# A graph-network kernel: ScalarE copies the next group's turned features ahead of its row transfers

## Chip, cores and metric

The kernel runs on one core of one Trainium2 chip. The metric is the device time of one execution in microseconds (us). The engines are TensorE (PE in the profile, its weight loads PEld), VectorE (DVE), ScalarE (ACT), GpSimd (POOL) and SyncE (SP).

## The reference

Two layers of a graph network over 6250 nodes of 128 features and 200,000 edges (src, dst), the edges sorted by dst:

```
h = relu(layernorm(x));  x = x + GCN(h)                     # two graph convolutions, 64 hidden
h = relu(layernorm(x))
w   = silu(edge_attr @ We1 + be1) @ We2 + be2               # per edge: 64 -> 128 -> 128
m   = w * (h[src] @ Wlin)                                   # per edge
agg = segment_sum(m, dst)                                   # per node
x   = x + h + silu(agg @ Wn1 + bn1) @ Wn2 + bn2
```

The change lies in the middle three lines, the edge stage.

## The kernel before

The first stages make a table lin_table = h @ Wlin in device memory, 128 floats a node. The edge stage then takes the 200,000 edges in 196 groups of 1024 (eight tiles of 128). Groups go in turns of four (RING = 4, ITERS = 49), with four slots for the features and for the gathered rows. Each engine has its own program, written out by hand; semaphores are its only ties to the others. Per group g:

- SyncE loads 256 KB of edge features into a slot (load_ea, L473). It waits for ea_turned: TensorE must have turned what was in the slot before.
- GpSimd gathers the rows of lin_table that the group's source indices name, one indirect transfer a tile (L544): eight for a group, seven for the last group of each turn. It waits for the indices (lin.idx_ready) and, since it writes over the slot of g - 4, for the messages of that group.
- The tile left out, the last one of the fourth group, comes in another way: 128 single rows of 512 bytes per turn, each a transfer of its own whose address is a register (fetch_rows; the register load is L386, the transfers are L390). SyncE issues 72 of them a turn, 18 a group, behind its feature load; ScalarE 56, 14 a group. They land in one of two buffers, a turn ahead of their use.
- TensorE, in this order: layer2(g) (L1550, L1554), layer1(g + 1) (L1543), turn_ea(g + 2) (L1535), group_sums(g - 1) (L1571). turn_ea transposes the features into the PSUM bank pd; layer1 multiplies them from ea_t in SBUF into pa; layer2 multiplies act_t into pb.
- ScalarE carries the results between these: the copy of the turned features pd -> ea_t (L786), two Silus pa -> act_t (L791), its 14 row transfers, and the copy of the indices for group g + 4 (after_gather, L666), for which it waits until the rows of group g have been gathered.
- VectorE multiplies pb with the gathered rows into messages (L1202, L1204, L1208), makes the one-hot matrices (L1212) and adds the group's sums to agg (L1225).

There is one ea_t and one bank pd. The copy waits for the transposes (ea_turned) and for layer 1 to have read ea_t (hid_mm); layer 1 and the next transposes wait for the copy (ea_out). In the order of before, ScalarE's work of one round is: copy of the features of group g + 1, its two Silus (which wait for layer 1 of these features), 14 row transfers, index copy. The layer-1 products of g + 1 can't start before that copy.

The program of ScalarE for one turn of four groups, in which edge_act is the copy, the Silus and the transfers:

```python
for s in range(RING):
    edge_act(it * RING + (s + 1), None if par is None else (it + 1, par, s))
    after_gather(lin, it, s, 1 if s == RING - 1 else 0)
```

Of the kernel before, what the change touches and what calls it, by code (L numbers as in the profile page):

```python
# [31 lines left out]
G = -(-N_EDGES // GE)  # L32
RING = 4
ITERS = G // RING
# [18 lines left out]
SP_ROWS = 72  # L53
ACT_ROWS = P - SP_ROWS
# [11 lines left out]
def gnn_kernel(nc, x, src, dst, edge_attr, W1, b1, W2, b2, We1, be1, We2, be2, Wlin, Wn1, bn1, Wn2, bn2, out):  # L66
    ctx = ExitStack()
    with ctx:
# [3 lines left out]
        def sem(name):  # L72
            return ctx.enter_context(nc.semaphore(name))
# [54 lines left out]
        def part(mem, at, n, dt=fp32):  # L128

            v = mem[:, at:at + n]  # L130
            return v if dt is fp32 else v.bitcast(dt)
# [61 lines left out]
        act_list = part(tmsg_f, 0, PICKS * ACT_ROWS, int32)[0:1, :].rearrange("a (k r) -> a k r", r=ACT_ROWS)  # L193
# [144 lines left out]
        act_rows_in = [sem(f"act_rows_in{i}") for i in range(2)]  # L338
# [9 lines left out]
        msg_ready = sem("msg_ready")  # L348


        passed = sem("passed")
# [30 lines left out]
        def fetch_rows(eng, table, k, par, chunk, first, here, rows_in):  # L382

            nth = next(row_names)
            regs = [eng.alloc_register(f"row{nth}_{n}") for n in range(here)]
            eng.load(regs, table[:, bass.ds(k - 1, 1), chunk * here:(chunk + 1) * here].rearrange("a k r -> a (k r)"))  # L386
            for n in range(here):
                row = first + chunk * here + n
                at = eng.snap(regs[n], donate=True, min_val=0, max_val=(NB * P - 1) * ROW_BYTES)
                eng.dma_start(aside[par][row:row + 1, :].bitcast(uint8), lin_bytes[:, bass.ds(at, ROW_BYTES)]).then_inc(rows_in[par], 16)  # L390
            for reg in regs:
                eng.free_register(reg)
# [205 lines left out]
        def _(act):  # L598
# [69 lines left out]
            def first_idx(ps):  # L668
                for s in range(RING):
                    next_idx(ps, s, s)  # L670

            def after_gather(ps, it, s, less=0):

                act.wait_ge(ps.gathered[s], it * (16 * (U - less)) + 16 * U)
                next_idx(ps, (it + 1) * RING + s, s)
# [104 lines left out]
            batch_steps(BATCHES, 1)  # L780


            def edge_act(g, rows=None):
                act.wait_ge(ea_turned, g + 1)
                act.wait_ge(hid_mm, g * 2)
                act.activation(ea_t[:, :], pd[:, :], ACT.Copy).then_inc(ea_out, 1)  # L786
                for h in range(2):
                    act.wait_ge(hid_mm, g * 2 + (h + 1))
                    if not isinstance(g, int) or g > 0:
                        act.wait_ge(w_mm, g * 2 + (h - 1))  # L790
                    act.activation(act_t[:, h, :], pa[:, h, :], ACT.Silu, bias=be1_col[:, :]).then_inc(hid_act, 1)  # L791
                if rows is not None:
                    if rows[2] == 0 and not isinstance(rows[0], int):
                        act.wait_ge(msg_ready, (rows[0] - 1) * (2 * RING))
                        act.sem_inc(passed, 1)
                    fetch_rows(act, act_list, rows[0], rows[1], rows[2], SP_ROWS, ACT_ROWS // RING, act_rows_in)

            first_idx(lin)
            edge_act(0)
            act.wait_ge(lists_in, 32)  # L800
            act.activation(act_list, act_list, ACT.Copy, scale=float(ROW_BYTES)).then_inc(lists_ready, 1)
            act.activation(sp_list, sp_list, ACT.Copy, scale=float(ROW_BYTES)).then_inc(lists_ready, 1)
# [2 lines left out]

            def act_turn(it, par=None):
                for s in range(RING):
                    edge_act(it * RING + (s + 1), None if par is None else (it + 1, par, s))
                    after_gather(lin, it, s, 1 if s == RING - 1 else 0)
            act_turn(0, 1)  # L810
            with act.Fori(0, PICKS // 2) as i:
                act_turn(i * 2 + 1, 0)
                act_turn(i * 2 + 2, 1)
            act_turn(PICKS)
            for s in range(RING - 1):
                edge_act((ITERS - 1) * RING + s + 1)


            def mlp_silu(k, n):
# [831 lines left out]
```

## Time and profile before

| | |
|---|---|
| median of 3 runs | 4159.28 us (4157.11 to 4165.47) |
| profiled execution | 4164.23 us |
| its span, first to last instruction | 4162.5 us |
| mean granted TensorE clock | 0.832 of full speed |
| busy share of the span | PE 74%, PEld 54%, DVE 50%, POOL 35%, ACT 23% |
| ScalarE's row transfers | 2632 |
| SyncE's row transfers | 3384 |
| gathers of GpSimd | 1516 |

The edge stage runs from about 1520 us to the end. All times within the profile are counted from the start of the span. Busy time doesn't hold the work of an engine's queue: register loads, waits and the issuing of transfers stand under ACTq and SPq. "issue" as a releaser means that nothing the profile shows was waited for, and "remote" that the releaser isn't known.

### The profile page before, as it was taken

The numbers are of one execution on the slowest core, as the hardware profiler recorded it, in microseconds if no ns is written. First come the engines' busy times: TensorE is split into PE (matmuls) and PEld (weight loads), VectorE is DVE, ScalarE is ACT, GpSimd is POOL, SyncE is SP. The second block draws the span as 40 slices with busy tenths as digits, with TensorE's granted clock in tenths as the row PEclk, the third lists the DMA queues.
The fourth block names the chain that finished last, engine by engine and source line by source line (L and its number), as shares of the span: only waits on it lengthen the run. The fifth ranks groups of instructions, "written<-read, shape, count | busy, mean of one in ns | idle before, by whom it ended". The sixth has DMA issues, their size and how long they took to land.

```text
span 4162.5 us, 82895 instructions
## 1 busy us (share of the span) xinstructions
PE 3076.9 (74%) x19882; PEld 2241.6 (54%) x19883; DVE 2097.4 (50%) x4806; ACT 960.4 (23%) x2058; POOL 1445.0 (35%) x1549
## 2 busy tenths in 40 slices
PE   6979999999988966666666666666666666666667
PEld 5633567777768954444444444444444444444445
DVE  8999999999984432233323333333223333322333
ACT  4101244566641121111111111111111111111111
POOL 0000000000000034555555555555555555555552
PEclk8989999999998977777777777777777777777778
DMA  2000111222237942222222222222222222222222
GB/s 52 0 0 32 47 78 78 95 114 114 116 139 286 348 148 54 61 60 60 58 57 60 61 61 60 60 60 57 60 61 60 60 60 60 58 60 61 60 57 56
DMA packets 289446, 325.50 MB, mean 78 GB/s; under 512 B 236303, under 2 KB 249640, under 8 KB 276606
## 3 DMA queue, kind: packets, MB, share of 16 engines
q1 hardware_dynamic: 234382, 218.90, 15.9%
q0 software_dynamic: 49504, 102.66, 8.6%
q14 instruction: 277, 2.27, 0.2%
q10 hardware_dynamic: 5264, 1.36, 0.1%
q8 instruction: 19, 0.31, 0.0%
HBM read 237.69 MB, written 85.09 MB: 78 GB/s over the span
## 4 chain that ended last, share of the span: by engine, by line
PE 40%; issue 25%; ACTq 23%; DVE 4%; ACT 3%; SPq 2%; another core or an unknown queue 1%; DVEq 1%; DMA 0%; POOL 0%; POOLq 0%
ACTq L390 18%; PE pa L1543 8%; PE pb L1395 8%; PE pa L1395 7%; PE pc L1389 5%; PE pd L1389 5%; ACTq L386 4%; PE pd L1353 2%; ACT shared L786 2%; SPq L390 2%; PE pf L1355 1%; PE pb L1554 1%; PE pc L1571 1%; PE pb L1480 1%
## 5 line engine op out<-in xcount | busy, mean ns | idle before, releaser
L544 POOL DMA_INDIRECT shared<-lin_table,idx x1516 | 1430.1, 943 | 1160.1 <-ACT idx L666 494.2
L1543 PE MATMUL pa<-shared,we_sb 64*128 64x512 f32 x784 | 387.1, 1080 | 920.4 <-ACT shared L786 818.9
L1543 PEld LDWEIGHTS pa<-shared,we_sb 64*128 64x128 f32 x784 | 93.1, 288 | 959.2 <-ACT shared L786 852.9
L573 POOL DMA_DIRECT2D lin_table<-c x12 | 9.2, 770 | 1499.0 <-issue 1308.7
L1225 DVE TENSOR_TENSOR agg<-agg,pf 128x128 f32 x98 | 28.3, 289 | 869.4 <-remote 837.6
L1554 PE MATMUL pb<-we_sb,shared 128*128 128x128 f32 x3136 | 463.1, 291 | 2.8 <-ACT shared L791 1.6
L1554 PEld LDWEIGHTS pb<-we_sb,shared 128*128 128x128 f32 x3136 | 387.3, 194 | 93.6 <-issue 90.0
L666 ACT ACTIVATE idx<-idx_all 128x8 int32 (+1 forms) x196 | 40.5, 208 | 1661.2 <-issue 1661.2
L1030 DVE TENSOR_SCALAR shared<-col_h,shared 128x784 bf16<-128x784 f16 x1092 | 404.3, 419 | 5.0 <-issue 4.3
L1225 DVE TENSOR_TENSOR agg<-agg,pc 128x128 f32 x98 | 28.3, 288 | 729.1 <-remote 721.7
L791 ACT ACTIVATE shared<-pa,be_col 128x512 f32<-128x512 f32 x392 | 247.9, 683 | 482.2 <-PE pa L1543 385.2
L1208 DVE TENSOR_TENSOR shared<-pb,shared 128x512 f32<-128x512 f32 x345 | 224.0, 684 | 213.6 <-issue 83.4
L1395 PE MATMUL pb<-shared,c 128*128 128x392 bf16 x1568 | 304.0, 329 | 1.7 <-DVE shared L1030 1.0
L1571 PE MATMUL pc<-shared 128*128 128x128 f32 x1568 | 277.9, 350 | 17.1 <-issue 13.3
L1535 PEld LDWEIGHTS pd<-ident,shared 128*128 128x128 f32 x784 | 136.7, 212 | 283.1 <-issue 283.1
L1571 PEld LDWEIGHTS pc<-shared 128*128 128x128 f32 x1568 | 275.9, 272 | 19.4 <-issue 16.9
L1571 PEld LDWEIGHTS pf<-shared 128*128 128x128 f32 x1568 | 277.0, 273 | 2.8 <-DVE shared L1212 2.1
L1571 PE MATMUL pf<-shared 128*128 128x128 f32 x1568 | 276.0, 350 | 1.9 <-DVE shared L1212 1.9
L1389 PE MATMUL pc<-table_sb,shared 128*128 128x192 bf16 x2450 | 237.1, 248 | 33.7 <-DVE table_sb L975 33.1
L1389 PEld LDWEIGHTS pc<-table_sb,shared 128*128 128x128 bf16 x2450 | 226.2, 142 | 48.3 <-issue 34.1
L1212 DVE TENSOR_TENSOR shared<-pe_iota,dl_f 128x1024 f32<-128x1024 f32 x196 | 240.1, 1225 | 6.7
L1212 DVE TENSOR_TENSOR shared<-pe_iota,dst_f 128x1024 f32<-128x1024 f32 x196 | 238.1, 1215 | 0.0
(238 smaller groups left out, 4273.0 us busy)
## 6 DMA issues: line engine op xcount, KB each, us to landing
adjacency<-shared SPq DMA_DIRECT2D x49, 1568.0 KB, 5.6
shared<-adjacency SPq DMA_DIRECT2D x49, 1568.0 KB, 8.4
table_sb<-lin_table SPq DMA_DIRECT2D x3384, 0.5 KB
shared<-in_edge_attr_dram SPq DMA_DIRECT2D x195, 256.0 KB
table_sb<-lin_table ACTq DMA_DIRECT2D x2632, 0.5 KB
shared<-lin_table,idx POOLq DMA_INDIRECT x1516
lin_table<-c POOLq DMA_DIRECT2D x12, 256.0 KB, 7.1
out_dram<-xr SPq DMA_DIRECT2D x12, 256.0 KB
```

The lines of the kernel that those rows point to most:

```text
L386: eng.load(regs, table[:, bass.ds(k - 1, 1), chunk * here:(chunk + 1) * here].rearrange("a k r -> a (k r)"))
L390: eng.dma_start(aside[par][row:row + 1, :].bitcast(uint8), lin_bytes[:, bass.ds(at, ROW_BYTES)]).then_inc(rows_in[par], 16)
L544: pool.indirect_dma_start(out=dest(s, j), out_offset=None, in_=table, in_offset=bass.IndirectOffsetOnAxis(ap=idx[:, s, j:j + 1], axis=0)). ...
L791: act.activation(act_t[:, h, :], pa[:, h, :], ACT.Silu, bias=be1_col[:, :]).then_inc(hid_act, 1)
L1030: return dve.tensor_scalar(to, col_h[:, :], keys[i][:, ahead:KC][:, bass.ds(tile, 1)], float(-WC * w), ALU.subtract, ALU.is_equal)
L1208: dve.tensor_tensor(msgs[s % 2][:, h, :, :], pb[:, h, :].rearrange("p (i f) -> p i f", f=F), rows[:, h, :, :], ALU.mult).then_inc(msg_read ...
L1212: return dve.tensor_tensor(to[:, :, :], iota_ps.rearrange("p (a d) -> p a d", a=1).to_broadcast([P, U, P]), bc(offsets, P), ALU.is_equal)
L1389: last = pe.matmul(bank[:, 0:TW], by_source[:, h, :], table_sb[:, h, :], start=(h == 0), stop=(h == NB - 1))
L1395: last = pe.matmul(ps[:, h, 0:WC // 2], lo, col[:, h * WC // 2:(h + 1) * WC // 2], start=first, stop=end)
L1543: pe.matmul(pa[:, h, :], we1_sb[half, :], ea_t[half, :], start=True, stop=True).then_inc(hid_mm, 1)
L1554: last = pe.matmul(pb[:, h, i * F:(i + 1) * F], act_t[:, h, i * P:(i + 1) * P], we2_sb[:, :], start=False, stop=(i == 3))
L1571: last = pe.matmul(lin_sums[s % 2], msgs[s % 2][:, h, i, :], hot_f[s % 2][:, 2 * i + h, :], start=(h == 0 and i == 0), stop=(h == 1 and i ...
```

## The change

edge_act is taken apart into three functions, and ScalarE's order becomes: two Silus of group g + 1, copy of the features of group g + 2, 14 row transfers, index copy. The features of group 1 are copied once ahead of the loop. The waits are the same as before, each with its instruction; the copy of group g + 2 so waits for turn_ea(g + 2) of the same round of TensorE. The orders of the other engines are as they were.

```diff
-            def edge_act(g, rows=None):
+            def features(g):
                 act.wait_ge(ea_turned, g + 1)
                 act.wait_ge(hid_mm, g * 2)
                 act.activation(ea_t[:, :], pd[:, :], ACT.Copy).then_inc(ea_out, 1)
+
+            def silus(g):
                 for h in range(2):
                     act.wait_ge(hid_mm, g * 2 + (h + 1))
                     if not isinstance(g, int) or g > 0:
                         act.wait_ge(w_mm, g * 2 + (h - 1))
                     act.activation(act_t[:, h, :], pa[:, h, :], ACT.Silu, bias=be1_col[:, :]).then_inc(hid_act, 1)
-                if rows is not None:
-                    if rows[2] == 0 and not isinstance(rows[0], int):
-                        act.wait_ge(msg_ready, (rows[0] - 1) * (2 * RING))
-                        act.sem_inc(passed, 1)
-                    fetch_rows(act, act_list, rows[0], rows[1], rows[2], SP_ROWS, ACT_ROWS // RING, act_rows_in)
+
+            def source_rows(k, par, s):
+                if s == 0 and not isinstance(k, int):
+                    act.wait_ge(msg_ready, (k - 1) * (2 * RING))
+                    act.sem_inc(passed, 1)
+                fetch_rows(act, act_list, k, par, s, SP_ROWS, ACT_ROWS // RING, act_rows_in)
 
             first_idx(lin)
-            edge_act(0)
+            features(0)
+            silus(0)
+            features(1)
...
             def act_turn(it, par=None):
                 for s in range(RING):
-                    edge_act(it * RING + (s + 1), None if par is None else (it + 1, par, s))
+                    g = it * RING + s
+                    silus(g + 1)
+                    features(g + 2)
+                    if par is not None:
+                        source_rows(it + 1, par, s)
                     after_gather(lin, it, s, 1 if s == RING - 1 else 0)
...
             for s in range(RING - 1):
-                edge_act((ITERS - 1) * RING + s + 1)
+                g = (ITERS - 1) * RING + s
+                silus(g + 1)
+                if g + 2 < G:
+                    features(g + 2)
```

## Rows read from the trace of the kernel before

**Rows 1.** The profile's page: chain by line, one group, one DMA issue.

```profile
ACTq L390 18%; PE pa L1543 8%; PE pb L1395 8%; PE pa L1395 7%; PE pc L1389 5%; PE pd L1389 5%; ACTq L386 4%; PE pd L1353 2%; ACT shared L786 2%; SPq L390 2%; PE pf L1355 1%; PE pb L1554 1%; PE pc L1571 1%; PE pb L1480 1%
...
L1543 PE MATMUL pa<-shared,we_sb 64*128 64x512 f32 x784 | 387.1, 1080 | 920.4 <-ACT shared L786 818.9
...
table_sb<-lin_table ACTq DMA_DIRECT2D x2632, 0.5 KB
```

**Rows 2.** ScalarE's groups, 1600 to 4000 us: count, busy, mean, idle before.

```profile
L791 ACT ACTIVATE shared<-pa,be_col 128x512 f32<-128x512 f32 x362 | 228.8, 683 | 387.8 <-PE pa L1543 344.2 <-issue 43.6
...
L666 ACT ACTIVATE idx<-idx_all 128x8 int32 (+1 forms) x181 | 37.7, 208 | 1589.1 <-issue 1589.1
```

**Rows 3.** ScalarE's timeline, 2590 to 2660 us: start, duration, instruction, count.

```profile
2591.90 0.21 ACT L666 ACTIVATE idx<-idx_all 128x8 int32 x1 [9.21 <-issue]
...
2596.64 7.78 ACTq L390 DMA_DIRECT2D table_sb<-lin_table  x14
2604.53 0.21 ACT L666 ACTIVATE idx<-idx_all 128x8 int32 x1 [8.35 <-issue]
...
2607.54 1.26 ACT L791 ACTIVATE shared<-pa,be_col 128x512 f32<-128x512 f32 x2 [2.24 <-PE pa L1543]
2611.08 7.11 ACTq L390 DMA_DIRECT2D table_sb<-lin_table  x14
2618.42 0.21 ACT L666 ACTIVATE idx<-idx_all 128x8 int32 x1 [9.61 <-issue]
...
2630.38 0.21 ACT L666 ACTIVATE idx<-idx_all 128x8 int32 x1 [7.75 <-issue]
...
2636.91 6.88 ACTq L390 DMA_DIRECT2D table_sb<-lin_table  x14
2643.94 0.21 ACT L666 ACTIVATE idx<-idx_all 128x8 int32 x1 [9.34 <-issue]
...
2648.68 8.27 ACTq L390 DMA_DIRECT2D table_sb<-lin_table  x14
2657.10 0.21 ACT L666 ACTIVATE idx<-idx_all 128x8 int32 x1 [8.89 <-issue]
```

**Rows 4.** GpSimd's timeline, 2590 to 2632 us: first and last gather of two groups.

```profile
2592.99 0.94 POOL L544 DMA_INDIRECT shared<-lin_table,idx  x1 [3.82 <-ACT idx L666]
...
2601.74 0.94 POOL L544 DMA_INDIRECT shared<-lin_table,idx  x1 [0.30 <-issue]
2605.63 0.95 POOL L544 DMA_INDIRECT shared<-lin_table,idx  x1 [2.94 <-ACT idx L666]
...
2614.37 0.94 POOL L544 DMA_INDIRECT shared<-lin_table,idx  x1 [0.30 <-issue]
```

**Rows 5.** The chain in order of time, 2596 to 2619 us: start, duration, what.

```profile
2599.40 0.70 ACTq L390
...
2613.14 0.22 ACTq L390
...
2614.26 0.71 issue
...
2617.09 0.19 ACTq L390
```

**Rows 6.** TensorE's timeline, 2605 to 2609 us: the four transposes.

```profile
2607.36 1.11 PE L1535 MATMUL pd<-ident,shared 128*128 128x128 f32 x4
```

**Rows 7.** SyncE's own waits, whole span: us in total, times, longest.

```profile
SPq L473 <- remote: 46.4, 2, 29.2
...
SPq L473 <- PE pd L1535: 15.9, 11, 11.4
```

**Rows 8.** GpSimd's timeline, 4030 to 4120 us: the runs at the stage's end.

```profile
4051.93 0.94 POOL L544 DMA_INDIRECT shared<-lin_table,idx  x1 [4.49 <-DVE shared L1208]
...
4106.52 0.94 POOL L544 DMA_INDIRECT shared<-lin_table,idx  x1 [11.31 <-DVE shared L1204]
```

**Rows 9.** ScalarE's timeline, 4030 to 4110 us: a Silu's wait.

```profile
4073.35 1.26 ACT L791 ACTIVATE shared<-pa,be_col 128x512 f32<-128x512 f32 x2 [17.68 <-remote]
```

## What I predicted, and why

> **What bounds the kernel now.** I read the page first, then the groups of ScalarE over the edge stage, then its timeline beside GpSimd's, then the chain in order of time.
>
> The page is tempting. TensorE sat idle 920 us ahead of the layer-1 products, 819 us of it put down to ScalarE's copy of the turned features, which is the instruction that the change moves [rows 1]. But the chain that ended last is made of something else: its largest entry by line is ScalarE's queue at L390, the row transfers, with 18% of the span, against 8% for the layer-1 products [rows 1]. So the question is what makes ScalarE reach its index copy (L666) so late; GpSimd waits for that copy.
>
> The groups over 1600 to 4000 us give the period: 181 index copies in 2400 us, 13.26 us a round [rows 2]. The same view gives what the present order costs ScalarE: 387.8 us of idle time ahead of the Silus, 2.14 us a round, which is the wait for the layer-1 products of the features just copied [rows 2].
>
> The timeline of ScalarE shows a round: index copy 2604.53, copy of the features behind it, first Silu 2607.54, 14 transfers from 2611.08, next index copy 2618.42 [rows 3]. GpSimd's timeline shows the other half of the loop: the first gather starts 1.10 us after the index copy (2605.63 after 2604.53), the eighth at 2614.37 [rows 4].
>
> The chain in order of time shows how the two hang together. ScalarE issues a row transfer every 0.30 us (0.21 of the transfer itself, the rest a register move and gaps), until seven are out at 2613.14. Then it goes in steps of 0.70 us in which nothing that the profile shows is waited for, and at 2617.09, 2.7 us after the start of the last gather, it is back at its pace, with four transfers left [rows 4, 5]. The round before has the same picture: eight transfers from 2596.64, then slow from 2599.40 until just ahead of the index copy at 2604.53, which comes 2.8 us after the start of its last gather at 2601.74 [rows 3, 4, 5]. No row names a cause. What the rows support is: while GpSimd gathers there comes a slow stretch, and it ends when the gathers end. So a round is 1.1 us from the index copy to the first gather, 8.74 us to the last one's start, 2.7 us to the end of the slow stretch, and the transfers still left, at 0.30 us each, with some 0.2 us to the index copy. With none left that is 12.7 us: the round from 2591.90 took 12.63. With four left it is 13.9: the round from 2604.53 took 13.89 [rows 3].
>
> **The change, part by part.** Per round nothing is added or removed on ScalarE: one copy, two Silus, 14 transfers, one index copy. The order changes.
>
> *The wait before the Silus goes.* The features of a group are copied a round ahead, so the layer-1 products follow TensorE's layer 2 of the group before without waiting for ScalarE, and they are finished when ScalarE comes to their Silus. The transfers stay behind one copy and two Silus, as before; they start earlier by the wait alone, 2.14 us [rows 2].
>
> *The wait added.* The copy now waits for four transposes that TensorE issues right behind layer 1. Behind that copy, on ScalarE's queue, stand the register load, 14 transfers and the index copy, and for these VectorE's messages and GpSimd's gathers. I cost it at nothing: the transposes take 1.11 us [rows 6] and the two Silus that run meanwhile 1.26 us [rows 3]. In the steady state they were also issued a whole row phase earlier. Should the cover be gone, because TensorE comes late, the wait is bounded by the same 1.11 us.
>
> *TensorE.* Its wait of 819 us ahead of layer 1 moves to ahead of layer 2, which needs the Silus. TensorE is off the loop, so this brings nothing by itself. SyncE's waits for free feature slots end earlier, too; it hardly waits there as it is [rows 7]. The shared feature buffer and the PSUM bank keep one copy each; layer 1 must have read the old features, which it has when its Silus run.
>
> *The price of 2.14 us.* It isn't 2.14 us a round, since the slow stretch ends with the gathers, wherever the transfers start. Lower bound of a gain: in the slow stretch a transfer (a move and the transfer) needs two steps of 0.70 us, 1.4 us [rows 5]; 2.14 us earlier puts 1.5 more of them there, which would have taken 1.5 x 0.30 = 0.46 us after it. Upper bound: two rounds whose transfers start 4.74 us after the index copy take 12.63 and 13.16 us, two with 6.55 and 6.53 us take 13.89 and 13.56 [rows 3]: 0.83 us for 1.80 us, so 0.99 us for 2.14. These rounds differ in more than the start. I take the lower one, because half the rounds already end with hardly a transfer left after the slow stretch (12.63 against 12.7 above) and have little to gain; the other half, at 13.7, can come down by about 1 us. That again makes about 0.5.
>
> *The sum.* 2632 transfers at 14 a round are 188 rounds [rows 1]. 188 x 0.46 = 86 us. The profiled execution took 4164.2 us (its span is 4162.5), so 4078; the median of the runs shown is 4.9 us lower, so 4073. With the upper price it is 188 x 0.99 = 186 us, 3973 us.
>
> **A rule that speaks against it.** SyncE issues the other 18 transfers of a round and the load of the features. It waited at L473 only 62.3 us in 13 waits of the whole stage [rows 7], so its queue is nearly always issuing. The Trainium skill, page "Perfetto Trace Analysis", section "What 'DMA-bound' means", counts a kernel as DMA-bound when an issuing engine's sequencer track is solid with DMA slices. By that rule the stage goes at SyncE's pace and the time would stay at 4159 us, where the sum above gives 4073.
>
> **The rivals.**
>
> *Gathers run together (slower).* If all 14 transfers are out before the slow stretch begins, ScalarE writes the next indices while GpSimd still gathers; GpSimd then goes on without a gap, and so does the slow stretch, in which TensorE's results and SyncE's transfers crawl. The trace has this once: at the end of the stage, where ScalarE has no rows to fetch, 31 gathers in two runs (four groups) took from 4051.93 to 4106.52, 54.6 us, 13.65 us a group [rows 8], and a Silu waited 17.68 us [rows 9]. That is 0.39 us a round more than 13.26; times 188 it is 73 us more, 4232 us. It is decided by where the slow stretch begins. The transfers need 14 x 0.30 = 4.2 us. Started 2.14 us earlier than 3.65 us after the first gather (2596.64 against 2592.99), they would be out by 5.7; the slow stretch began at 6.4 there (2599.40) [rows 4, 5]. That speaks for this rival. Against it: in the other round it began at 7.8 (behind 2613.14, with the first gather at 2605.63) [rows 4, 5], and in both it came behind the seventh or eighth transfer, as if it hung on their number and not on the time; then six are left, and the index copy can't come early.
>
> *SyncE sets the pace (no change).* The round stays 13.26, the time 4159. For it: the 62.3 us. Against it: SyncE's rate isn't fixed, since it crawls in the same slow stretch, and some of its waits in the trace are real waits for a free slot, the longest 11.4 us with a known releaser [rows 7].
>
> *The indices come in the slow stretch (more gain).* If the transfers end within it, GpSimd's idle time shrinks below the 12.7 us above. This is the upper price, 3973 us or less; the floor is eight gathers at 1.25 us, 10 us a round, far below what I expect to be reached.
>
> **How the numbers follow.** Forecast (some 4010 to 4140 us) 0.46; more gain 0.14; no change 0.12; gathers together 0.28. A difference of 0.2%, 8 us, is about what a measurement of this kernel can tell. So faster 0.60, same 0.12, slower 0.28. The likeliest is 4073 us. The range has to reach into both of its neighbours: down to 3950, a little below the upper price, and up to 4235, the price of the gathers run together; about 0.08 lies below and 0.10 above.
>
> **What would show it.** Right: the Silus follow the index copy with no wait for TensorE; the 14 transfers start some 2 us earlier; the wait ahead of L1543 for the copy is gone and one ahead of L1554 has come; rounds of 12.6 to 13.0 us, of which no kind is as long as 13.9. Gathers together: GpSimd runs of 15 or 16 gathers within the stage, and Silus that wait long. SyncE: the same 13.26, and VectorE's messages waiting for rows of SyncE's list. The forecast is wrong above all if the slow stretch isn't set by the gathers' end but by the transfers themselves, since then earlier transfers only bring it earlier.

## The result: slower by 8.5%

| | before | after |
|---|---|---|
| median, measured side by side | 4156.96 us (4151.41 to 4165.47, 8 runs) | 4509.62 us (4503.17 to 4516.79, 8 runs) |
| span of the profiled execution | 4162.5 us | 4504.6 us |
| mean granted TensorE clock | 0.832 | 0.796 |

The ratio is 1.085, 95% interval 1.0838 to 1.0863. Spread over 188 rounds the 352.7 us are 1.88 us a round. I had predicted 4073 us, with 3950 to 4235 as the range. Ratios with an interval, here and below, count the executions within 1.5% of the fastest of their kernel; that matters for one kernel alone, after with 64 to 64 rows, where six of ten count and all ten would give 0.989.

The lower clock doesn't explain the loss: two kernels below that are faster than before ran at a lower clock as well, 0.825 (ratio 0.9781) and 0.816 (0.978, with SyncE's rows left out).

First the page of after, with the lines that answer to [rows 1]: the chain by engine and by line, and two groups (line numbers lie 12 further on: the layer-1 products are now L1555, the first half of a message L1220). Columns of a group: busy, mean ns, then the idle time before it and what ended most of it.

```profile
SPq 42%; PE 28%; issue 24%; DVE 4%; another core or an unknown queue 1%; DVEq 1%; ACT 0%; DMA 0%; POOL 0%; ACTq 0%; POOLq 0%
SPq L390 28%; SPq L386 10%; PE pb L1407 7%; PE pa L1407 7%; PE pc L1401 4%; PE pd L1401 4%; SPq L473 3%; PE pd L1365 2%; PE pf L1367 1%; DVE shared L1042 1%; PE pb L1492 1%; DVE loop L1042 1%; SPq L487 1%; DVEq L1042 0%
...
L1220 DVE TENSOR_TENSOR shared<-pb,shared 128x512 f32<-128x512 f32 x345 | 233.0, 688 | 1610.5 <-DMA table_sb<-lin_table 1282.7
...
L1555 PE MATMUL pa<-shared,we_sb 64*128 64x512 f32 x784 | 324.7, 914 | 8.4 <-ACT shared L786 5.9
```

The 920 us ahead of the layer-1 products are gone, down to 8.4. The chain has changed hands: in place of ScalarE's queue (L390 with 18%) stands SyncE's (SPq), 28% for its row transfers and 10% for its register loads. And VectorE's messages now wait 1283 us for row transfers to land, where the whole trace of before has 62.4 us of such waits.

The groups of ScalarE over 1600 to 4000 us, which answer to [rows 2]:

```profile
L793 ACT ACTIVATE shared<-pa,be_col 128x512 f32<-128x512 f32 x318 | 207.5, 685 | 459.3 <-PE pa L1555 254.2 <-issue 185.4 <-remote 19.5
L786 ACT ACTIVATE shared<-pd 128x512 f32<-128x512 f32 x158 | 94.4, 597 | 273.4 <-remote 236.8 <-issue 36.4
L666 ACT ACTIVATE idx<-idx_all 128x8 int32 (+1 forms) x159 | 33.1, 208 | 1352.5 <-issue 1352.5
```

159 index copies in 2400 us are 15.09 us a round, where there were 181 and 13.26. How a round got longer is seen in ScalarE's timeline, 2590 to 2660 us, which answers to [rows 3]:

```profile
2602.46 0.21 ACT L666 ACTIVATE idx<-idx_all 128x8 int32 x1 [11.27 <-issue]
2602.63 1.27 ACT L793 ACTIVATE shared<-pa,be_col 128x512 f32<-128x512 f32 x2
2603.79 0.60 ACT L786 ACTIVATE shared<-pd 128x512 f32<-128x512 f32 x1
2604.52 8.38 ACTq L390 DMA_DIRECT2D table_sb<-lin_table  x14
2612.29 0.21 ACT L666 ACTIVATE idx<-idx_all 128x8 int32 x1 [7.91 <-issue]
...
2622.88 0.60 ACT L786 ACTIVATE shared<-pd 128x512 f32<-128x512 f32 x1 [6.38 <-remote]
2626.24 4.50 ACTq L390 DMA_DIRECT2D table_sb<-lin_table  x14
2630.96 0.21 ACT L666 ACTIVATE idx<-idx_all 128x8 int32 x1 [7.48 <-issue]
```

At 2602.63 the change does what it was meant to do: the Silus follow the index copy at once, and the 14 transfers start 2.06 us behind it in place of 4.74 to 6.55. The next index copy is therefore at 2612.29, while the eighth gather of the group is just starting. Not every round is like that: the next 14 transfers start 13.95 us behind their index copy (2626.24 after 2612.29). Over 1600 to 4000 us they start 8.4 us behind it on average, where before it was 6.0, and the Silus wait 459.3 us in all, more than the 387.8 of [rows 2]. GpSimd's timeline (it answers to [rows 4]) shows what comes of the early index copy: sixteen gathers in one run, the first of the first group, the last of the second, and then a gap of 10 us:

```profile
2603.55 0.95 POOL L544 DMA_INDIRECT shared<-lin_table,idx  x1 [3.79 <-ACT idx L666]
...
2622.31 0.95 POOL L544 DMA_INDIRECT shared<-lin_table,idx  x1 [0.30 <-issue]
2633.30 0.95 POOL L544 DMA_INDIRECT shared<-lin_table,idx  x1 [10.05 <-DVE shared L1216]
```

Over the whole stage the runs go 7, 8, 16 in nearly every turn (44 runs of 16); before they went 7, 8, 8, 8. The chain of waits over 1600 to 4000 us says for whom the others stand still meanwhile (columns: total us, times, longest):

```profile
DVE shared L1220 <- DMA table_sb<-lin_table: 1076.0, 39, 29.6
...
PE pb L1562 <- DVE shared L1220: 780.8, 39, 21.4
...
POOL shared L544 <- DVE shared L1216: 387.8, 38, 12.3
...
ACT shared L786 <- remote: 236.8, 64, 7.1
```

Once a turn VectorE waits some 27 us for the rows fetched aside, TensorE waits 20 us for VectorE, GpSimd 10 for its messages, and ScalarE's copy 6 in all (the row names no releaser; by the program it is TensorE). These waits point at one source, SyncE's list of rows; without SyncE's rows, below, the first two are gone. SyncE's timeline in after, and then in the kernel before, each for one turn:

```profile
2598.63 8.49 SPq L390 DMA_DIRECT2D table_sb<-lin_table  x18
...
2612.64 16.80 SPq L390 DMA_DIRECT2D table_sb<-lin_table  x18
2629.73 0.40 SPq L473 DMA_DIRECT2D shared<-in_edge_attr_dram  x1
2631.95 11.27 SPq L390 DMA_DIRECT2D table_sb<-lin_table  x18
...
2647.88 6.07 SPq L390 DMA_DIRECT2D table_sb<-lin_table  x18
...
2658.70 0.70 SPq L390 DMA_DIRECT2D table_sb<-lin_table  x1
```

```profile
2598.28 9.32 SPq L390 DMA_DIRECT2D table_sb<-lin_table  x18
...
2610.11 10.52 SPq L390 DMA_DIRECT2D table_sb<-lin_table  x18
...
2625.38 8.36 SPq L390 DMA_DIRECT2D table_sb<-lin_table  x18
...
2637.36 9.73 SPq L390 DMA_DIRECT2D table_sb<-lin_table  x18
...
2651.62 3.37 SPq L390 DMA_DIRECT2D table_sb<-lin_table  x4
```

SyncE's turn took 53.34 us and takes 60.07. Of the 6.7 us more, the 72 transfers take 4.7 (42.63 against 37.93), the register loads and feature loads between them 2.0. Over 1600 to 4000 us a set of 18 takes 10.7 us on average, before 9.2, and the register loads did not get longer (2.1 us on average, before 2.3). Of the set of 16.80 us the first eight transfers take 13.6, until 2626.26, which is 4.0 us after the start of the last of the sixteen gathers; the other ten take 3.2. SyncE waits for nobody: in 1600 to 4000 us the trace of after has no wait of its queue at all, and that of before has this one:

```profile
SPq L473 <- PE pd L1535: 4.5, 10, 0.7
```

### The profile page after: what moved, and what is told of

Read it like the earlier page. It is cut to its first block, busy times and chain, and to the rows that moved or that the text cites. A ratio compares the mean times of both kernels' runs of the same rounds, so it can differ in the third digit from the quotient of the medians.

```text
span 4504.6 us, 82941 instructions
## 1 busy us (share of the span) xinstructions
PE 3064.6 (68%) x19882; PEld 2224.7 (49%) x19883; DVE 2104.4 (47%) x4806; ACT 964.7 (21%) x2058; POOL 1448.8 (32%) x1549
## 4 chain that ended last, share of the span: by engine, by line
SPq 42%; PE 28%; issue 24%; DVE 4%; another core or an unknown queue 1%; DVEq 1%; ACT 0%; DMA 0%; POOL 0%; ACTq 0%; POOLq 0%
SPq L390 28%; SPq L386 10%; PE pb L1407 7%; PE pa L1407 7%; PE pc L1401 4%; PE pd L1401 4%; SPq L473 3%; PE pd L1365 2%; PE pf L1367 1%; DVE shared L1042 1%; PE pb L1492 1%; DVE loop L1042 1%; SPq L487 1%; DVEq L1042 0%
## 5 line engine op out<-in xcount | busy, mean ns | idle before, releaser
L1220 DVE TENSOR_TENSOR shared<-pb,shared 128x512 f32<-128x512 f32 x345 | 233.0, 688 | 1610.5 <-DMA table_sb<-lin_table 1282.7
L1566 PE MATMUL pb<-we_sb,shared 128*128 128x128 f32 x3136 | 684.2, 385 | 333.0 <-ACT shared L793 320.4
L1562 PE MATMUL pb<-be_parts,ones 3*128 3x512 bf16 x392 | 187.9, 479 | 933.5 <-DVE shared L1220 932.0
L1566 PEld LDWEIGHTS pb<-we_sb,shared 128*128 128x128 f32 x3136 | 582.3, 277 | 467.2 <-ACT shared L793 350.6
L1562 PEld LDWEIGHTS pb<-be_parts,ones 3*128 3x128 bf16 x392 | 36.8, 94 | 995.9 <-issue 969.7
L1555 PE MATMUL pa<-shared,we_sb 64*128 64x512 f32 x784 | 324.7, 914 | 8.4 <-ACT shared L786 5.9
L1401 PE MATMUL pd<-table_sb,shared 128*128 128x192 bf16 x2352 | 225.4, 246 | 0.0
L697 ACT ACTIVATE shared<-pa 128x784 bf16<-128x784 f32 x196 | 161.2, 823 | 286.3 <-PE pa L1407 286.3
L1401 PEld LDWEIGHTS pd<-table_sb,shared 128*128 128x128 bf16 x2352 | 215.7, 142 | 12.9
L697 ACT ACTIVATE shared<-pb 128x784 bf16<-128x784 f32 x196 | 161.5, 824 | 268.9 <-PE pb L1407 268.9
L1583 PE MATMUL pf<-shared 128*128 128x128 f32 x1568 | 207.3, 288 | 14.2 <-issue 12.3
```

The costliest lines, as they stand in the source:

```text
L697: act.activation(adj[i][:, w * WC:(w + 1) * WC].rearrange("p (h c) -> p h c", h=2), win_ps[w % 2][:, :, 0:WC // 2], ACT.Copy, accum_out=co ...
L1220: dve.tensor_tensor(msgs[s % 2][:, h, :, :], pb[:, h, :].rearrange("p (i f) -> p i f", f=F), rows[:, h, :, :], ALU.mult).then_inc(msg_read ...
L1401: last = pe.matmul(bank[:, 0:TW], by_source[:, h, :], table_sb[:, h, :], start=(h == 0), stop=(h == NB - 1))
L1555: pe.matmul(pa[:, h, :], we1_sb[half, :], ea_t[half, :], start=True, stop=True).then_inc(hid_mm, 1)
L1566: last = pe.matmul(pb[:, h, i * F:(i + 1) * F], act_t[:, h, i * P:(i + 1) * P], we2_sb[:, :], start=False, stop=(i == 3))
```

## Experiments

Theory A: the gathers that run together cost the time. Theory B: SyncE's queue sets the pace. Theory C: the wait that the change adds ahead of the copy costs it. Theory D came up on the way: the time of SyncE's register loads. Ratios are to the kernel before on the same chip, with their 95% intervals.

**The gathers held apart.** ScalarE waits, ahead of its index copy, until the gathers of the group before have landed.

```diff
                         source_rows(it + 1, par, s)
+                    if s == 0:
+                        act.wait_ge(lin.gathered[RING - 1], it * (16 * ASIDE) + 16 * U)
+                    else:
+                        act.wait_ge(lin.gathered[s - 1], it * (16 * U) + 2 * (16 * U))
                     after_gather(lin, it, s, 1 if s == RING - 1 else 0)
```

> The changed kernel, and ScalarE copies the next indices only when all gathers of the group ahead of it have landed, so that two groups' gathers can't run together. Theory A (the gathers run together, the slow stretch gets longer, and SyncE, which issues its transfers in it, falls behind and sets the pace): back to the time before or under it, 4050 to 4160 us, and VectorE's waits for rows (1283 us in the changed kernel) fall under 300 us. Theory B (SyncE's queue sets the pace whether gathers run together or not, since TensorE asks for its rows earlier): no help, 4450 us or more.

Measured: 4327.28 us, 1.032 (1.0302 to 1.0339). No run of sixteen is left in GpSimd's timeline. More than half of the loss is gone (5.3 of 8.5 points, 220 us, 1.17 us a round), and 0.73 us a round stays. That lies between the two expectations. The page's chain and the waits over 1600 to 4000 us say where:

```profile
SPq 41%; PE 30%; issue 23%; DVE 4%; DVEq 1%; another core or an unknown queue 1%; DMA 0%; ACT 0%; POOL 0%; ACTq 0%; POOLq 0%
...
DVE shared L1224 <- DMA table_sb<-lin_table: 780.1, 32, 28.6
```

SyncE's rows still come late. A is a part, not the whole.

**SyncE's rows left out**, from the kernel after and from the one before. The 72 transfers a turn and VectorE's wait for them are gone.

```diff
-                    if par is not None:
-                        fetch_rows(sp, sp_list, it - 1, par, s, 0, SP_ROWS // RING, sp_rows_in)
...
-                    dve.wait_ge(sp_rows_in[par], before_it * (16 * SP_ROWS) + 16 * SP_ROWS)
...
```

> The changed kernel without SyncE's row transfers and without VectorE's wait for them (72 of the 128 rows of the tile left out of the gathers are not fetched, so their messages are made from what lies in the buffer). Theories A and B, in which SyncE's queue sets the pace: well under the time before, 4000 us or less. Theory C (gathers that run together slow all engines down by themselves, SyncE is only one of them): still slower than before, 4250 us or more.

> The kernel before, also without SyncE's row transfers and VectorE's wait for them. If SyncE's queue is no limit in the kernel before (the loop over ScalarE and GpSimd is): 4130 to 4160 us, as before. If it is a limit there too: under 4100 us.

Measured: after without them 4100.42 us, 0.978 (0.9748 to 0.9813); before without them 4073.78 us, 0.9717 (0.9694 to 0.9739). The first lies between the expectations, the second meets the one by which SyncE was a limit before as well. The two lie 0.6 points apart, though after still has 44 runs of sixteen gathers: where no rows of SyncE can come late, gathers that run together cost little (1.1 points, by the same kernel with the hold at the end of this section). SyncE now waits for free slots, in before (over 1600 to 4000 us):

```profile
SPq L473 <- PE pd L1530: 1972.6, 165, 15.5
```

That is 10.5 us for each of the 188 index copies of that stretch. Leaving SyncE's transfers out is worth 2.8%: they held the kernel before up as well, if less. That need not have been by SyncE's pace. ScalarE's 14 transfers take 6.6 us a round on average there, before 7.1, and this makes 0.5 of the 0.6 us a round.

**ScalarE's rows left out, gathers held apart.** This leaves SyncE's queue beside the gathers alone.

```diff
-                    if par is not None:
-                        source_rows(it + 1, par, s)
...
-                    dve.wait_ge(act_rows_in[par], before_it * (16 * ACT_ROWS) + 16 * ACT_ROWS)
...
```

> The changed kernel with ScalarE held until the gathers of the group before have landed, and without ScalarE's 56 row transfers a turn (those 56 edges of the tile fetched aside are wrong). With ScalarE's rows it had a ratio of 1.032, and SyncE's 18 transfers took 9 to 11 us a round. If SyncE's crawl hangs on ScalarE's transfers being in flight at the same time: SyncE's 18 transfers take 7 us or less, and the time falls below 4050 us. If it hangs on the gathers alone: they still take 9 us or more, and SyncE still sets the pace, about 4250 us or more.

Measured: 4158.36 us in a single run, beside 4157.48. The time lies between the two expectations. The 18 transfers take 6.75 to 11.29 us, 9.7 on average, as they do with ScalarE's rows (9.7): this crawl hangs on the gathers. SyncE has 42% of the chain, and a turn takes 53.78 us (2604.35 to 2658.13):

```profile
2604.35 11.29 SPq L390 DMA_DIRECT2D table_sb<-lin_table  x18
...
2620.39 10.48 SPq L390 DMA_DIRECT2D table_sb<-lin_table  x18
...
2633.54 10.27 SPq L390 DMA_DIRECT2D table_sb<-lin_table  x18
...
2648.50 6.75 SPq L390 DMA_DIRECT2D table_sb<-lin_table  x18
2655.91 0.40 SPq L473 DMA_DIRECT2D shared<-in_edge_attr_dram  x1
2658.13 1.88 SPq L390 DMA_DIRECT2D table_sb<-lin_table  x6
```

This is the number that my reading of the kernel before lacked: with no row transfers of ScalarE beside it and no wait of its own, SyncE's queue needs as long a round as the kernel before took (181 index copies in 1600 to 4000 us in both, 13.26 us). It had nothing to give. Set against the run with the hold alone (1.032), it also says that ScalarE's transfers, where the change puts them, cost SyncE 3.2%, the 0.73 us a round that the hold had left. On average this time lies not within the sets of 18 but between them: from the last transfer of a set to the next register load it is 2.1 us with ScalarE's rows and 1.0 without.

**Two transfers of a round moved from SyncE to ScalarE**: 64 rows each in place of 72 and 56. First on the kernel after, then as a control on the one before.

```diff
-SP_ROWS = 72
+SP_ROWS = 64
```

> The changed kernel with 64 rows of each turn fetched by SyncE and 64 by ScalarE, in place of 72 and 56: two transfers a round move from SyncE's queue to ScalarE's. Theories A and B: SyncE's turn gets shorter by eight transfers of 0.32 to 1.4 us, 2.6 to 11 us of 60.6, so 4020 to 4390 us; with ScalarE's rows longer, gathers also run together less. Theory C: within 1% of the changed kernel, 4465 to 4555 us.

> The kernel before, with the rows split 64 to 64: SyncE issues 16 a round in place of 18, ScalarE 16 in place of 14. Theory B (SyncE's queue also set the pace of the kernel before, nearly): faster than before, ratio 0.97 to 0.99, and the share of SyncE's queue in the chain goes down. My prediction's loop (ScalarE and GpSimd set the pace before): two more transfers a round on ScalarE at 0.30 us, 0.6 us a round, times 188 rounds 113 us: ratio about 1.027. If it comes out as the changed kernel with 64 to 64 did (0.985), the order of ScalarE's work is worth nothing once SyncE is relieved; if it is above 0.995, the change of order is worth something there.

Measured: after with 64 to 64 rows 4142.73 us (4098.0 to 4182.16, 10 runs), 0.9845 (0.9816 to 0.9874): one constant turns the loss of 8.5% into a gain. These 10 points are not the two transfers alone, since SyncE's register loads get shorter with 16 addresses as well (below). Before with 64 to 64 4204.94 us, 1.0117 (1.0101 to 1.0133): slower. There SyncE waits 312.9 us in 150 waits for free slots, and the chain is ScalarE's:

```profile
PE 40%; ACTq 30%; issue 21%; DVE 4%; ACT 3%; DVEq 1%; another core or an unknown queue 1%; DMA 0%; SPq 0%; POOL 0%; POOLq 0%
```

So ScalarE's loop did bound the kernel before, as I had it, with SyncE's queue right beside it. In this pair the change of order is worth 1.0117 to 0.9845, 113 us or 0.60 us a round, though SyncE is relieved and not out of the way: in the changed kernel its queue still has 35% of the chain and no wait in 1600 to 4000 us.

A further step, 56 rows for SyncE and 72 for ScalarE (the two address lists in each other's place):

```diff
-SP_ROWS = 72
+SP_ROWS = 56
```

> The changed kernel with 56 rows for SyncE (14 a round) and 72 for ScalarE (18 a round), the two lists in each other's place in SBUF. Theory B (SyncE's queue sets the pace): SyncE is relieved by two more transfers, but ScalarE now has 18, so the bound passes to ScalarE's loop: ratio 0.98 to 1.02. If SyncE were still far the slower one, it would go on falling, to about 0.97. Theory A: no gathers run together, and the time rises with ScalarE's rows, 2 x 0.30 us a round above the 64 to 64 kernel: about 1.01.

Measured: 4294.68 us, 1.0335 (1.032 to 1.0351). That is above all that was expected. ScalarE's queue has the most of the chain, 33%. It is 4.9 points more than with 64 to 64, 1.1 us a round, where two transfers at 0.30 us make 0.6. ScalarE's register load has grown as well, from 1.20 to 2.83 us in the median; the next runs show what that hangs on.

**Register loads.** In the 64-to-64 kernel SyncE's load of 16 addresses took far less than that of 18 in after. Each row: shortest, median and longest ns; the first is of after, the second of after with 64 to 64 rows. (In the kernel before the median was 1.95 us: the change did not make these loads longer.)

```profile
L386 SPq TENSOR_LOAD <-table_sb x188: 16/1684/3864, 1576.8 to 4433.8; - x188
```

```profile
L386 SPq TENSOR_LOAD <-table_sb x188: 4/702/1419, 1585.1 to 4040.3; - x188
```

So the 64-to-64 kernel with SyncE's list one word (4 bytes) further on:

```diff
-        sp_list = part(table_w, 2 * F, PICKS * SP_ROWS, int32)
+        sp_list = part(table_w, 2 * F + 1, PICKS * SP_ROWS, int32)
```

> The changed kernel with 64 to 64 rows, which had a ratio of 0.985 and whose SyncE loads its 16 addresses in a median of 0.70 us. Here SyncE's list lies one word (4 bytes) further on, so that no load of 16 words starts at a multiple of 64 bytes; all counts are the same. Theory D (a register load of words that cross such a border goes in many more steps, and this, not the two transfers less, is what relieved SyncE): SyncE's load goes to about 1.5 to 2 us, and the ratio to 1.02 to 1.06. Theory B with the number of transfers alone (18 to 16 a round): nothing changes, 0.98 to 0.99.

Measured: 4418.72 us, 1.053 (1.0497 to 1.0563).

```profile
L386 SPq TENSOR_LOAD <-table_sb x188: 1337/3437/3484, 1584.5 to 4344.4; - x188
```

The same 16 words take 3.44 us in the median in place of 0.70, longer than expected, and the kernel loses 6.9 points, 1.5 us a round. That the place of the words alone costs this is shown; part of it comes by way of gathers that run together, 20 runs of 15 or 16 where the kernel with 64 to 64 rows has 5. The reverse, the kernel after with 72 rows whose 18 addresses come as 16 aligned words and 2 from a list of their own, without and with the hold:

```diff
...
-            eng.load(regs, table[:, bass.ds(k - 1, 1), chunk * here:(chunk + 1) * here].rearrange("a k r -> a (k r)"))
+                eng.load(regs[0:16], table[:, bass.ds(k - 1, 1), chunk * 16:(chunk + 1) * 16].rearrange("a k r -> a (k r)"))
+                eng.load(regs[16:18], rest[:, bass.ds(k - 1, 1), chunk * 2:(chunk + 1) * 2].rearrange("a k r -> a (k r)"))
...
```

> The changed kernel with its 72 to 56 rows, but SyncE's 18 addresses of a group come by two register loads, 16 words from a multiple of 64 bytes and 2 words from a list of their own. Theory D (the load of 18 words is what makes SyncE late): SyncE gets some 1 us a round back, 188 us, and with it fewer gathers run together: ratio 1.085 down to 0.99 to 1.04. Theory B with the transfers alone: ratio 1.07 to 1.10.

> The same, and ScalarE held before its index copy until the gathers of the group before have landed, so that no two groups' gathers can run together. If gathers run together (1.085 to 1.032 when they are held apart) and SyncE's load are the two causes and add up: ratio 0.98 to 1.00, faster than the kernel before. If a third cause is left (SyncE's 18 transfers in the slow stretch): it stays at 1.01 to 1.03.

Measured: 4487.04 us, 1.0695 (1.0676 to 1.0714), and with the hold 4270.86 us, 1.0174 (1.0155 to 1.0193). The two loads take 1.14 and 0.48 us in the median, which looks like little against 1.68. But the loads of after go from 0.02 to 3.86 us, and their average is 2.1 us a round against 1.4 for the two: 0.7 us saved, of which 1.5 points, 0.33 us, come back either way. In the first of the two runs SyncE's 18 transfers took 11.8 us a round in place of 10.7. The expectation for theory D was missed. The hold and the loads together don't bring the kernel to the time of before, as the sum of two causes should have; the second expectation, a third cause in SyncE's 18 transfers, is the one met, for the time; the cause itself is argued.

**The copy behind the transfers.**

```diff
                     silus(g + 1)
-                    features(g + 2)
                     if par is not None:
                         source_rows(it + 1, par, s)
+                    features(g + 2)
```

> The changed kernel with 72 to 56 rows as it was, but ScalarE's copy of the next group's turned features moved behind its 14 row transfers, ahead of the index copy: its transfers no longer wait for TensorE's transposes. Theory C (the wait that the change adds ahead of the transfers, 284 us over 1600 to 4400 us of the changed kernel, is the loss): the loss goes down to some 4230 us, ratio 1.02. Theories A and B (gathers run together, SyncE's queue crawls): ScalarE's transfers start still earlier, so the gathers still run together and the ratio stays at 1.06 to 1.10.

Measured: 4180.6 us, 1.0057 (1.0039 to 1.0075), nearer to C than to A and B. But the run doesn't tell them apart, since the edit brings the old wait back: the Silus again come one round of TensorE behind the copy (1600 to 4000 us),

```profile
L793 ACT ACTIVATE shared<-pa,be_col 128x512 f32<-128x512 f32 x359 | 227.1, 684 | 385.0 <-issue 198.5 <-PE pa L1555 186.5
```

385.0 us of idle time where the kernel before had 387.8 [rows 2]. It is nearly the order of before, with the index copy between the copy and the Silus, at nearly the time of before. What it does show: with ScalarE's transfers held back by that wait, gathers run together no more often than before, and SyncE's queue is in step again (63.4 us of waits). Against C speak other runs: with the hold the copy waits 55.6 us over 1600 to 4000 us and 3.2% are lost; without ScalarE's rows as well it waits 104.0 us and nothing is lost.

**What the slow steps hang on.** The kernel before with one gather a group in place of eight.

```diff
-                    gather(lin, lin_table, linear_rows, s, tiles if s == RING - 1 else U)
+                    gather(lin, lin_table, linear_rows, s, 1)
...
```

> The kernel before with one gather a group in place of eight (the other seven tiles' rows are not fetched, the messages take what lies there), to see what the 0.70 us steps of ScalarE's and SyncE's queues hang on. If on the gathers: the steps of 0.70 us are gone or rare, 14 transfers take some 4.2 us, and the kernel's time falls to about 3500 us. If on the row transfers themselves (so many in flight): 14 transfers still take about 7 us and the time stays above 4000 us.

Measured: 3529.79 us in a single run. ScalarE's 14 and SyncE's 18 transfers, from their timelines:

```profile
2605.01 4.54 ACTq L390 DMA_DIRECT2D table_sb<-lin_table  x14
...
2606.64 5.73 SPq L390 DMA_DIRECT2D table_sb<-lin_table  x18
```

14 transfers take 4.54 us, 0.32 each, and 18 take 5.73: the steps of 0.70 us are gone with the gathers.

**Both remedies together**: 64 to 64 rows, and the hold.

> The changed kernel with 64 to 64 rows, and ScalarE held before its index copy until the gathers of the group before have landed. Without the hold it had a ratio of 0.985 and nearly no gathers run together. Theory A (gathers run together cost the time): nothing left to gain, 0.98 to 0.99. Theory B (SyncE's queue alone): the hold changes nothing either, or costs up to 1% where ScalarE now waits. A ratio below 0.975 would say that the few groups still run together cost more than their number says.

Measured: 4064.51 us, 0.9781 (0.9766 to 0.9796), 90 us faster than the kernel before, and the fastest here of those that leave nothing out. The hold is worth 0.6 points beside the 0.9845 of 64 to 64 rows without it. No groups run together, SyncE is out of the chain, the copy of the features waits for nothing, the Silus wait 58.3 us where it was 387.8 (1600 to 4000 us):

```profile
L793 ACT ACTIVATE shared<-pa,be_col 128x512 f32<-128x512 f32 x376 | 237.7, 683 | 58.3 <-issue 58.2
L786 ACT ACTIVATE shared<-pd 128x512 f32<-128x512 f32 x187 | 111.6, 597 | 0.0
```

Its chain in order of time answers to [rows 5] (start, duration, what; the first gather of this group starts at 2603.16, the last at 2611.90):

```profile
2603.94 0.45 ACTq L390
...
2606.91 0.21 ACTq L390
...
2607.46 0.76 issue
2608.22 0.70 ACTq L390
...
2613.88 0.69 ACTq L390
...
2614.66 0.21 ACTq L390
```

The transfers start 0.8 us after the first gather, and the slow steps begin at 2607.46, 4.3 us after it; before they began at 6.4 and about 7.8. They end at 2614.6, 2.7 us after the last gather's start, just as before.

**The change's own worth, with SyncE out of the way**: the hold, without SyncE's rows, to be set against the kernel before without them.

> The changed kernel with the same hold, and without SyncE's 72 row transfers a turn (those 72 edges are wrong), to be set against the kernel before with the same left out (ratio 0.972): neither SyncE nor gathers run together can cost anything here, so what is left is the change's own worth on ScalarE. By my prediction's price, 0.46 us a round or 86 us: ratio 0.95. By its upper price, 0.99 us a round: 0.93. If an earlier start of ScalarE's transfers only brings their slow steps earlier: 0.965 to 0.975, no gain.

Measured: 4020.89 us, 0.9666 (0.9644 to 0.9688), against 0.9717: 0.5 points, 0.11 us a round, which lies in the range expected for no gain. Here the hold itself stands in the way: ScalarE's index copies waited 1699 us for gathers to land. Without the hold the order cost 0.6 points (0.978 against 0.9717), since gathers ran together. So the worth of the order is not settled: by pairs of runs it is -0.14 and 0.11 us a round without SyncE's rows, 0.60 with 64 to 64 rows, and 0.74 with these and the hold (1.0117 to 0.9781).

## Why the prediction was wrong

*The wait before the Silus goes, the transfers start earlier*: right as a step, where TensorE isn't held up by others. In after layer 1 waits 8.4 us in place of 920, but the Silus wait 459.3 us in place of 387.8, and the transfers start 2.06 us behind the index copy in some rounds alone. With both remedies the Silus wait 58.3 us.

*The added wait costed at nothing*: right where nothing else holds TensorE up, 0.0 us in the 64-to-64 kernel with the hold. The bound of 1.11 us set on it was wrong: in after the copy waits 273.4 us in 158 rounds, at one time 7.1. It waits where TensorE is held up by late rows or, without SyncE's rows, where gathers run together (113.8 us; 0.0 with the hold).

*The price of 2.14 us, 0.46 us a round with 0.99 as the upper end*: the size is neither shown nor refuted; the four pairs give -0.14 to 0.74, and that the 0.60 between the two 64-to-64 kernels lies between 0.46 and 0.99 proves little, since SyncE is not out of that chain. The mechanism I took was half right. The slow steps do hang on the gathers (with one gather a group they are gone) and end with them. But in the rounds read their beginning moves with the transfers, 2.3 to 3.5 us behind ScalarE's first one, which the prediction named as the thing that would hurt it most.

**The step that failed** is the bound: "the round" was taken as ScalarE's loop with GpSimd alone, and SyncE's queue was set aside because its rate isn't fixed. It isn't, and that is how the change went wrong. Beside the gathers SyncE's queue needs 13.26 us a round even without ScalarE's rows, as much as the whole round took, so whatever slows it is paid in full. The change let the gathers of two groups run together, so that one of SyncE's four sets crawled for 16.8 us (1.17 us a round come back when they are held apart), and put ScalarE's transfers where SyncE's queue steps more slowly for them (the other 0.73, gone when ScalarE's rows are left out as well). The two make up the 1.88 by construction, as the second is what the first leaves. That SyncE's queue carries the loss is shown by after without SyncE's rows, 0.978.

*The rule set against it* held for the bound in after, and not for the time. The Trainium skill, page "Perfetto Trace Analysis", section "What 'DMA-bound' means", counts a sequencer track that is solid DMA slices as the bound. The trace agrees in the main: no wait of SyncE's queue in 2400 us of after, 4.5 us in before, and SPq 42% of the chain, but of the turn of 60.1 us only 42.6 are row transfers, and register loads have 10% of the chain. The prediction took from it that the time stays; SyncE's pace itself fell, from 53.3 to 60.1 us a turn.

*The rival of the gathers run together* had the right sign and picture: runs of sixteen, long waits of TensorE. Its price, 0.39 us a round, was read at the end of the stage, where ScalarE has no rows left to issue. Its condition was wrong as well: not all 14 transfers have to be out ahead of the slow steps; it is enough that they end before the gathers do. *The rival of SyncE* had the right engine and the wrong time, since it held the pace constant. Each was priced as if the other didn't happen, and they came together.

## What to carry to other kernels

An engine's queue that hardly waits has nothing to give, even when the chain names another: ask what it needs by itself, for example by leaving the other engines' share of the same work out, before anything is moved to run beside it. When one engine is freed to run earlier, look at what its earlier output starts, here the next group's gathers, and whether that lands on the queue without slack. The remedy then can be a small one: shift two transfers, place the addresses well, hold the early one back.

## What the runs showed of the hardware

A register load from SBUF costs by where it starts as much as by its length: 16 words in sets 64 bytes apart take 0.70 us in the median on SyncE's queue and 1.20 on ScalarE's, one word further on SyncE's take 3.44 us. Per register that is 0.04 to 0.07 and 0.21 us. The border need not be 64 bytes. In the run with one gather a group SyncE's sets of 18 words, 72 bytes apart, alternate between 1.56 us, where a set starts a multiple of 16 bytes into its list, and 3.85, where it starts 8 bytes past one; ScalarE's 14 words, 56 bytes apart, alternate in the same way between 1.40 and 3.20. So a median over such loads says little.

The Trainium skill, page "Runtime: NRT & Kernel Launch", section "Instruction fetch mechanics", states some 200 ns a register for the register load, which that page describes as one from HBM. The load off the border agrees with it (0.21), the aligned one is far below.

While GpSimd's indirect gathers run, the queues of ScalarE and SyncE go in steps of 0.70 us an instruction, so that a transfer with its register move takes up to 1.4 us, in place of 0.30 us for both. The steps begin only some microseconds after transfers have started, go on until 2.7 us behind the start of the last gather (4.0 behind the run of sixteen shown), and vanish when seven of eight gathers are left out. Which resource the two share was not measured.
